# Half 1's expert tiles begun behind all of half 0's in the second of two expert layers

### What does this kernel compute?

```python
logits = x_flat @ Wr + br
probs = softmax(logits); topk_w, topk_idx = top_k(probs, 2)
topk_w = topk_w / sum(topk_w)
h = einsum('nc,ech->neh', x_flat, W1) + b1
h = (h - mean(h)) * rsqrt(var(h) + 1e-5) * g1 + be1
h = gelu(h)
expert_out = einsum('neh,eho->neo', h, W2) + b2
y = sum(take(expert_out, topk_idx) * topk_w)
x = x + 0.5 * y
```

### What does the change do?

In the sixth layer only (`apart` is True there and False in the fourth), TensorE and ScalarE finish groups 16 to 23, with nothing of half 1 between them, and then open half 1 as half 0 was opened: turn_in(24), then turn_in and hidden of three groups, before round 24. VectorE computes the inverse roots of group 23 alone and of group 24 alone, where it took both as a pair; the pairs behind them are the same. No arithmetic is added or left out except that one chain of small VectorE operations is run twice, for four or three columns each.

```diff
--- before.py
+++ after.py
@@ -1160,7 +1160,8 @@
                 for g in range(NGR):
                     moe_sync_load(sp, m, g)
 
-        def moe_tensor(pe, pair, between):
+        def moe_tensor(pe, pair, between, apart):
+
             u0 = NGR * pair[0].i
             last = u0 + 2 * NGR
             where = {}
@@ -1231,7 +1232,21 @@
                 hidden(u)
                 between(u - u0)
             routed(pair[1])
-            for u in range(u0, last - LEAD):
+            first = u0
+            if apart:
+                for u in range(u0, u0 + NGR):
+                    turn(u)
+                    if u + LEAD + 1 < u0 + NGR:
+                        turn_in(u + LEAD + 1)
+                    if u + LEAD < u0 + NGR:
+                        hidden(u + LEAD)
+                    out(u)
+                first = u0 + NGR
+                turn_in(first)
+                for u in range(first, first + LEAD):
+                    turn_in(u + 1)
+                    hidden(u)
+            for u in range(first, last - LEAD):
                 turn(u)
                 if u + LEAD + 1 < last:
                     turn_in(u + LEAD + 1)
@@ -1251,7 +1266,7 @@
         def out_bank(left):
             return TURN_IN_BANKS[1] if left == 2 else OUT_BANK
 
-        def moe_scalar(act, pair, between):
+        def moe_scalar(act, pair, between, apart):
             u0 = NGR * pair[0].i
             last = u0 + 2 * NGR
 
@@ -1298,9 +1313,26 @@
             def store(u):
                 moe_scalar_store(act, pair[(u - u0) // NGR], (u - u0) % NGR)
 
-            for u in range(u0, last - LEAD):
+            first = u0
+            if apart:
+                first = u0 + NGR
+                for u in range(u0, first):
+                    gelu(u)
+                    if u > u0:
+                        store(u - 1)
+                    if u + LEAD + 1 < first:
+                        rows(u + LEAD + 1)
+                    if u + LEAD < first:
+                        squares(u + LEAD)
+                    out_in(u)
+                store(first - 1)
+                for u in range(first, first + LEAD + 1):
+                    rows(u)
+                    if u < first + LEAD:
+                        squares(u)
+            for u in range(first, last - LEAD):
                 gelu(u)
-                if u > u0:
+                if u > first or u > u0 and not apart:
                     store(u - 1)
                 if u + LEAD + 1 < last:
                     rows(u + LEAD + 1)
@@ -1317,7 +1349,7 @@
             out_in(last - 1)
             store(last - 1)
 
-        def moe_vector_tiles(dve, vs, pair, behind):
+        def moe_vector_tiles(dve, vs, pair, behind, apart):
             u0 = NGR * pair[0].i
 
             def summed(u):
@@ -1349,13 +1381,14 @@
 
             last = u0 + 2 * NGR - 1
             for u in range(u0 - 1, last + 1, 2):
-                groups = range(max(u, u0), min(u + 1, last) + 1)
-                for v in groups:
-                    summed(v)
-                dve.wait_ge(t.sqr, groups[-1] + 1)
-                vs.finish(Chain(rstds(groups[0], groups[-1])))
-                for v in groups:
-                    scaled(v)
+                two = range(max(u, u0), min(u + 1, last) + 1)
+                for groups in [[v] for v in two] if apart and u + 1 == u0 + NGR else [two]:
+                    for v in groups:
+                        summed(v)
+                    dve.wait_ge(t.sqr, groups[-1] + 1)
+                    vs.finish(Chain(rstds(groups[0], groups[-1])))
+                    for v in groups:
+                        scaled(v)
             behind()
 
         def moe_vector_add(dve, vs, m):
@@ -2182,12 +2215,12 @@
             def behind_m3():
                 moe_vector_add(dve, vs, m3[0])
                 vs.finish(Chain(norm_vector_stats(dve, vs, n4, 0, False, False)))
-            moe_vector_tiles(dve, vs, m3, behind_m3)
+            moe_vector_tiles(dve, vs, m3, behind_m3, False)
             lin_vector(dve, vs, m3, n4, n5, m5)
 
             def behind_m5():
                 moe_vector_add(dve, vs, m5[0])
-            moe_vector_tiles(dve, vs, m5, behind_m5)
+            moe_vector_tiles(dve, vs, m5, behind_m5, True)
             moe_vector_add(dve, vs, m5[1])
 
         @block.scalar
@@ -2230,7 +2263,7 @@
             norm_scalar_apply(act, n3, 1)
             moe_scalar_scales(act, m3[0])
             moe_scalar_gate(act, m3[1])
-            moe_scalar(act, m3, lambda: moe_scalar_scales(act, m3[1]))
+            moe_scalar(act, m3, lambda: moe_scalar_scales(act, m3[1]), False)
             lin_scalar(act)
             raw_scalar(act, 2, 0)
             norm_scalar_apply(act, n5, 0)
@@ -2239,7 +2272,7 @@
             raw_scalar(act, 3, 1)
             norm_scalar_apply(act, n5, 1)
             moe_scalar_gate(act, m5[1])
-            moe_scalar(act, m5, lambda: moe_scalar_scales(act, m5[1]))
+            moe_scalar(act, m5, lambda: moe_scalar_scales(act, m5[1]), True)
 
         @block.tensor
         def _(pe):
@@ -2290,7 +2323,7 @@
                     moe_tensor_turn_bases(pe, m3[1])
                 if k == 2:
                     moe_tensor_scales(pe, m3[1])
-            moe_tensor(pe, m3, between_m3)
+            moe_tensor(pe, m3, between_m3, False)
             pe.wait_ge(t.yc, 2 * NGR)
 
             def turned_before(g):
@@ -2330,7 +2363,7 @@
                     moe_tensor_turn_bases(pe, m5[1])
                 if k == 2:
                     moe_tensor_scales(pe, m5[1])
-            moe_tensor(pe, m5, between_m5)
+            moe_tensor(pe, m5, between_m5, True)
 
 
 def shape_constants(np):
```

### What does the profiler show before the change?

The page is one execution under the profiler, slowest core; times in us unless marked ns, Lnnn a source line. Parts: engine busy times, 40 slices in busy tenths (PEclk is TensorE's granted clock), DMA queues, the critical chain, the costliest instruction groups (busy, mean ns, idle before and its releaser), DMA issues.

```text
span 629.9 us, 9476 instructions
## 1 busy us (share of the span) xinstructions
PE 516.0 (82%) x3033; PEld 271.2 (43%) x3033; DVE 484.7 (77%) x1373; ACT 327.2 (52%) x645; POOL 142.1 (23%) x188
## 2 busy tenths in 40 slices
PE   7687979989999999899485899877897886899800
PEld 3353322322222232244252677655555454777600
DVE  6987988897888998876987666797888759666722
ACT  2345546865666677698231678745232102678700
POOL 3000020000000000000075702754000073712645
PEclk9877969998999999999777899998697878899955
DMA  5004500027733100000134385421000015272432
GB/s 199 3 1 136 110 1 1 12 72 138 205 119 93 43 3 2 1 2 4 29 146 135 109 245 170 121 80 34 2 2 1 0 55 152 71 213 81 131 99 67
DMA packets 55981, 48.62 MB, mean 77 GB/s; under 512 B 5758, under 2 KB 48190, under 8 KB 55678
## 3 DMA queue, kind: packets, MB, share of 16 engines
q1 hardware_dynamic: 35326, 31.31, 18.2%
q0 software_dynamic: 4224, 8.59, 4.8%
q10 hardware_dynamic: 16384, 8.13, 4.5%
HBM read 24.94 MB, written 20.60 MB: 72 GB/s over the span
## 4 chain that ended last, share of the span: by engine, by line
PE 48%; DVE 24%; issue 10%; POOL 7%; DMA 5%; ACT 4%; SPq 2%; POOLq 0%; ACTq 0%; DVEq 0%
PE ps L747 7%; PE ps L716 7%; PE ps L737 7%; POOL rows_in L1105 5%; DVE arena L803 4%; PE ps L1193 4%; PE ps L1216 3%; POOL arena L1130 2%; PE ps L1555 2%; PE ps L545 2%; PE ps L1174 2%; PE ps L1201 1%; DMA row<-in_rows 1%; ACT arena L1687 1%; DVE stat L249 1%
## 5 line engine op out<-in xcount | busy, mean ns | idle before, releaser
L803 DVE TENSOR_REDUCE arena<-ps 128x1 f32<-128x512 f32 x256 | 162.4, 684 | 27.0 <-PE ps L716 26.6
L869 ACT ACTIVATE arena<-ps 128x512 f32<-128x512 f32 x256 | 138.4, 603 | 61.4 <-PE ps L737 59.9
L716 PE MATMUL ps<-arena 96*128 96x512 bf16 x256 | 99.1, 399 | 7.9 <-DVE arena L803 6.8
L737 PE MATMUL ps<-arena 99*128 99x512 bf16 x256 | 97.2, 391 | 3.3 <-DMA arena<-arena 2.7
L1105 POOL DMA_INDIRECT rows_in<-xl,route x64 | 62.6, 978 | 149.5 <-DVE route L1061 131.2
L1130 POOL DMA_INDIRECT arena<-rows_out,route x64 | 61.3, 958 | 79.5 <-DMA rows_out<-arena 52.8
L747 PE MATMUL ps<-arena 128*32 128x512 f32 x512 | 69.9, 619 | 0.6 <-ACT arena L869 0.4
L737 PEld LDWEIGHTS ps<-arena 99*128 99x128 bf16 x256 | 25.1, 100 | 75.7 <-ACT arena L869 47.0
L716 PEld LDWEIGHTS ps<-arena 96*128 96x128 bf16 x256 | 25.3, 100 | 51.2 <-DVE arena L803 33.3
L1280 ACT ACTIVATE arena<-ps,route 128x128 f32<-128x128 f32 x124 | 46.4, 460 | 1.4 <-PE ps L1201 1.2
L1327 DVE TENSOR_REDUCE arena<-arena 128x4 f32<-128x512 f32 (+1 forms) x32 | 21.2, 663 | 30.9 <-ACT arena L1270 30.9
(11 more groups left out here) (283 smaller groups left out, 854.0 us busy)
## 6 DMA issues: line engine op xcount, KB each, us to landing
arena<-rows_in SPq DMA_DIRECT2D x28, 256.0 KB, 4.3
rows_out<-arena ACTq DMA_DIRECT2D x28, 256.0 KB, 2.6
rows_in<-zerob SPq DMA_DIRECT2D x2, 1920.0 KB, 11.2
arena<-att_parts SPq DMA_DIRECT2D x12, 256.0 KB, 9.0
arena<-in_consts SPq DMA_DIRECT2D x2, 1024.0 KB, 6.0
arena<-zerob SPq DMA_DIRECT2D x1, 2048.0 KB, 12.5
arena<-att_parts SPq DMA_DIRECT2D x14, 128.0 KB, 7.5
att_parts<-arena SPq DMA_DIRECT2D x6, 256.0 KB
```

Source lines behind the costliest of these rows:

```text
L716: pe.matmul(ps[:, bank, :], a_qs[0:96, b, h, j * P:(j + 1) * P], a_ks[0:96, b, h, keys * 512:(keys + 1) * 512], start=True, stop=True).the ...
L737: pe.matmul(ps[:, score_bank(n), :], a_ks[0:99, b, h0 + h4, i * P:(i + 1) * P], a_qs[0:99, b, h0 + h4, half * 512:(half + 1) * 512], start ...
L803: nc.vector.tensor_reduce(a_nm[:, k % 2, o % 2, k // 2:k // 2 + 1], ps[:, bank, :], AX.X, ALU.max, negate=True).then_inc(a.mpu, 1)
L869: nc.scalar.activation(a_p[:, n % 16, :], ps[:, score_bank(n), :], ACT.Exp, scale=0.25).then_inc(a.ex, 1)
```

### How long did it take before?

| | |
|---|---|
| median of 3 runs | 627.23 us (626.36 to 627.79) |
| the profiled execution | 632.1 us, span 629.9 us |
| mean granted TensorE clock | 0.891 |
| TensorE busy | 516.0 us (82%) |
| VectorE busy | 484.7 us (77%) |
| ScalarE busy | 327.2 us (52%) |
| GpSimd busy | 142.1 us (23%) |
| ScalarE squares, line 1270, mean of one | 599 ns |
| first Gelu of the sixth layer to last store | 542.4 to 599.9 us of the span |

### What was predicted before the run?

It took a three-engine chain (turn, Gelu, second matmul, next turn) to set the sixth layer's pace. Terms -1.1 + 7.7 + 1.1 = +7.7 us, plus 0.5 for the clock, gave 635.4 us, range 632.5 to 639.0.

### What happened to the run time?

Run time went up by 1.4%.

The changed kernel is slower: the ratio of its times to those of the kernel before is 1.0142, 95% interval 1.0114 to 1.0171. That is less than 2%, with the whole interval above 1.

What follows compares the result with a forecast made beforehand.

Steps and rivals of the forecast that it cites:

- all behind: After turn(25): later rounds, stores, half 1's gather and the end move with it, at 0 us of further change.
- Half 0's last rounds keep their pace: Sixth layer, rounds 21 to 23: still about 3.7 us each without half 1's work, the chain through Gelu being the same.
- The late load is saved: End of half 0: without TensorE's 0.93 us wait for half 1's first load, its last output ends 1.1 us earlier.
- The opening: Before turn(24): half 1's pipeline is filled anew on the path, from turning in to scaling, costing 7.7 us.
- The clock: New gap on TensorE: a fall of the granted clock would add up to 3 us, of which 0.5 was taken.
- The wait for the next pair: At turn(25): the pair behind group 24 is scaled about 4.8 us after it, a round is 3.7; 1.1 us more.
- Half 0's gather starts earlier, off the path: GpSimd: half 0's gather starts 1.1 us earlier, off the path.
- The strongest way to a faster kernel: Rounds 21 to 23 shrink (5.1 us), no pair wait (1.1), last gather 2.5 us sooner: about 626.2 us; faster 0.04.

### Why was the prediction right?

**The main cause.** The change makes the pipeline of the expert layer start a second time. A group of four tiles is turned in on TensorE, copied by ScalarE, goes through its first matmul, is squared by ScalarE, and summed and scaled by VectorE; then its round follows: turn on TensorE, Gelu on ScalarE, second matmul (turn(24) is the turn of group 24, in round 24). Groups 16 to 23 are half 0's, groups 24 to 31 half 1's. With half 1's groups begun only behind half 0's last one, the second matmuls of groups 23 and 24 lie 13.00 us apart for 3.47, and those of 24 and 25 4.71 for 3.80: +10.44 us. Against that stand 1.65 us saved in half 0's last rounds; the rest of the layer and the way to the end differ by no more than 0.22 us, so it is +8.67 us in the traces, and 8.36 us in the medians (638.00 and 629.64 us; ratio 1.0142, 1.0114 to 1.0171). That it is the opening is shown by three runs. With only VectorE changed (the inverse roots of groups 23 and 24 taken one after the other) and without the new order of TensorE and ScalarE the kernel took as long as before (ratio 0.9996, 0.9967 to 1.0026). With one group of half 1 brought forward into half 0's last rounds the stretch from group 23 to 25 fell from 17.71 to 12.23 us and the ratio to 1.0043. With the same order in the fourth layer too the ratio was 1.0293, about twice the cost. A fourth run, with filler matmuls on TensorE in the gaps, kept the clock up there and gave back 0.7 us of the 13.00.

The prediction was 635.4 us, 8.2 us above the 627.23 us then known, with a range of 632.5 to 639.0 us. Ten runs of the kernel before gave 629.64 us later, so the difference is what can be compared: 8.2 us forecast, 8.36 measured. In the traces its terms came out like this (the opening runs from the first turning-in of half 1 to turn(24)):

| us | forecast | measured |
|---|---|---|
| half 0's last rounds | -1.1 | -1.65 |
| low clock ahead of the opening | +0.5 | +0.66 |
| opening, to turn(24) | +7.7 | +8.50 |
| turn(24) to turn(25), beyond a round | +1.1 | +1.28 |
| all behind | 0 | -0.12 |
| sum | +8.2 | +8.67 |

The path was right and each term is near. That the sum is off by less than 0.5 us is partly luck: the opening was put 0.80 us too low, and the saving in half 0's last rounds 0.55 us too low, and these two misses work against each other. Point by point:

- **Half 0's last rounds keep their pace.** Forecast: rounds 21 to 23 still cost about 3.7 us when nothing of half 1 is put between, since turn, Gelu, second matmul and next turn are one chain, which sets the pace before as after. The time is right: they stand 3.56 us apart, and TensorE waits 1.41 to 1.65 us in each for Gelu. The reason is only half right. In the kernel before TensorE had no idle time in these rounds (in round 22 Gelu was done by 568.44 us, and the second matmul came at 568.62, behind TensorE's other work), so its own work set the 3.68 us, and the chain of two engines, TensorE and ScalarE, lay just 0.1 us below it. Taking the work out bought that 0.1 us a round and no more, as it had stood where TensorE would otherwise wait. Between two Gelus ScalarE also copies the preceding group out, and each time Gelu began 0.5 us behind the start of that copy; which of turn and copy it waited for these traces do not separate.
- **The late load is saved.** Forecast -1.1 us: half 1's first load no longer holds up TensorE, which had waited 0.93 us for it. From the second matmul of group 19 to that of group 20 it took 3.56 us for 4.82, -1.26; with the later rounds a little shorter it was -1.65 in all.
- **The opening.** Forecast 7.7 us from the start of turning in to turn(24). Measured 8.50 (570.13 to 578.63). Two terms were too small. From the start of turning in to ScalarE's copy it took 1.23 us for 0.6: the forecast had ScalarE free, but it first copied group 23's output out (570.37) and issued its store (570.89 to 571.26), and the copy began at 571.36. The low clock was not the reason, as with filler, at a granted clock of 1.00, it took 1.19 us. And TensorE, which has that work ahead of turn(24) in its program, was still in group 26's first matmul when group 24's values were ready at 578.29, 0.34 us before turn(24).
- **The clock.** Forecast: a fall in the new gap, up to 3 us, 0.5 taken. The granted clock was 0.50, the lower of its two levels (1.2 GHz), from 568.2 to 571.6 us. With filler in the gaps, which held it at 1.00 there, the stretch from group 23 to 24 was 0.7 us shorter. The size is right. The place is not quite: the clock fell before half 0 was finished, behind the three rounds in which TensorE waited for Gelu, and what it cost lay in group 23's second matmul (1.44 us to the next row for 0.78). The opening itself took 8.45 us with the clock up and 8.50 with it down.
- **The wait for the next pair.** Forecast +1.1 us at turn(25), read from how far VectorE scaled the pair 17, 18 behind group 16 (4.79 us). Turn(24) to turn(25) took 5.02 us for 3.74: +1.28. The price was near and the reason only half told. The pair 25, 26 was scaled 5.31 us behind group 24 (582.91 and 577.60), as its squares come late: copies, first matmuls and squares of the three groups run one after the other, 2.65 us a group, and VectorE waited 0.57 us for those of group 26. Part of these 2.65 us is ScalarE's order, which squares each group before it copies the next: with the last two the other way round the step was 1.85 us.
- **Half 0's gather starts earlier, off the path.** Right: counted from the second matmul of group 19 it began 19.25 us later (573.83 us), where it had been 20.26 (577.01 us). The end hangs on half 1's gather, and the way from the last second matmul to the end is 31.64 us for 31.54.
- **The strongest way to a faster kernel** had rounds 21 to 23 shrink to TensorE's own 2 us. They did not; they wait for Gelu.

The Trainium skill, in Perfetto Trace Analysis, Optimization Strategy, says that a kernel whose regimes are bound by different engines may gain from interleaving them. This case agrees: with the opening interleaved with half 0's closing rounds, as before, it took 7.27 us from the second matmul of group 23 to that of 25, and with the two apart 17.71 us.

### What carries over to other kernels?

A software pipeline over two batches pays its filling once if it runs through the border and twice if it stops there, and the filling is the latency through all engines, not the busy time of one: here 8.5 us from the first turning-in to the first turn, for rounds of 3.6. Before work is moved out of an engine's stream, see whether it stands in a gap that another engine causes: there it is nearly free, and taking it out gained 0.1 us a round here. Count also what the other engines still have to finish of the first batch when the second one opens, as ScalarE's copy-out and store here. If a late load must be kept from holding up the first half, bring at least the first group of the second half forward: with one group in half 0's last two rounds, 5.48 of the 10.44 us came back, 0.8 of them by the order of ScalarE that came with it.

### What did the runs show of the hardware?

TensorE's clock fell though its longest idle stretch in the 12 us before was 1.65 us. In the changed kernel the engine was busy for 7.55 of the 12.00 us up to 567.5 us, and the clock fell at about 568.2. Busy time by stretch (from:to, us, PE, PEld, DVE, ACT, POOL, clock, DMA share, GB/s):

```profile
555.50:567.50 12.00, 7.55 (x52) 5.54 (x50) 6.86 (x31) 7.41 (x19) 0.00 (x0) 1.00 0.82 231
567.90:568.20 0.30, 0.03 (x1) 0.04 (x1) 0.00 (x0) 0.21 (x1) 0.00 (x0) 1.00 0.55 162
568.20:568.70 0.50, 0.50 (x2) 0.07 (x2) 0.00 (x0) 0.00 (x0) 0.00 (x0) 0.52 1.02 290
...
571.30:571.60 0.30, 0.30 (x3) 0.30 (x2) 0.00 (x0) 0.24 (x1) 0.00 (x0) 0.50 0.00 0
571.60:572.00 0.40, 0.31 (x3) 0.04 (x1) 0.00 (x0) 0.36 (x1) 0.00 (x0) 0.96 0.45 132
```

The kernel with the order changed in both layers showed it in both, at the second matmul of each half 0's last group (1.65 us for 0.94). The Trainium skill (TensorE: Matmul & The Clock Gate, A second HAM failure mode: psum-queue depth-cycling) tells of a kernel in which frequent short idles between groups of matmuls make the clock go back and forth between its two levels. These traces agree in part: the clock fell behind three rounds with waits of 1.60, 1.65 and 1.41 us, once, and rose again at 571.6; that cost 0.7 us in the gap. With one group brought forward, which put TensorE to work for 8.72 of the same 12.00 us, the clock stayed at 1.00 over the border:

```profile
555.50:567.50 12.00, 8.72 (x65) 6.96 (x63) 7.30 (x31) 7.41 (x19) 0.00 (x0) 1.00 0.83 236
567.50:570.20 2.70, 2.70 (x20) 1.96 (x19) 0.38 (x1) 2.25 (x6) 0.00 (x0) 1.00 0.37 101
```

The kernel with filler had its fall in the last rounds instead, behind waits of 0.46, 1.00 and 0.50 us, where the changed kernel has the same waits and no fall; why stays open.
